# Cross-attention over 128 batches: the third block of the value products shared by two batches, the value products moved within a slot, and another order in the prologue

## The diff under test

Three things change. The third block of two batches goes into one pass over four column groups: the even batch's call writes its own heads to column groups 0 and 1 and the odd batch's to 2 and 3 of its bank, and the odd batch's call does only two blocks. The copy of an odd batch therefore reads its third block from the other bank, and the bank is free only when both batches are copied. In slot 4 the value products come right behind the scores, ahead of the key job 2 of the next group, and the copies on ScalarE are put in the same order; in slot 1 the first transpose of the values goes before the second part of the transposes. In the prologue VectorE sums unit 0 before the third small copy, ScalarE copies key bank 0 before it rounds x, and the DMA of unit 0 is issued before the stores of the small keys and the loads for the next group.

```diff
@@ -279,6 +279,17 @@
                     if live(b + 2, B):
                         load_res(b + 2, s % 2)
 
+            def move(g, u, half):
+
+                n = g * NU + u
+                at = half * UH // 2
+                if half == 0:
+                    sp.wait_ge(scaled, n + 1)
+
+                after(sp, tr_filled, NCH * (n - 1) + NCH // 2 * (half + 1))
+                sp.dma_start(probs_r[:, at:at + UH // 2, :].bitcast(fp32), probs[:, u * UH + at:u * UH + at + UH // 2, :])\
+                  .then_inc(moved[half], 16)
+
             def load_w(dst, s, which, loaded):
 
                 sp.dma_start(dst[:, :, which * C:(which + 1) * C],
@@ -308,6 +319,8 @@
             sp.dma_start(wo_raw[0:CT, 2, :], wo[2 * P:C, :]).then_inc(w_o_loaded, 16)
             sp.wait_ge(pads_made, N_PADS)
             sp.dma_start(wo_raw[CT:CT + 1, 2, :], bo.rearrange("(a c) -> a c", a=1)).then_inc(w_o_loaded, 16)
+            move(0, 0, 0)
+            move(0, 0, 1)
             sp.wait_ge(small_freed, N_SMALL)
             for i in range(2):
                 load_res(i, i)
@@ -315,17 +328,6 @@
             sp.dma_start(small_scr[2:G].rearrange("g p n -> p g n"),
                          small_all[:, 2:G, :, :, :].rearrange("p g m b t -> p g (m b t)")).then_inc(small_rest_stored, 16)
 
-            def move(g, u, half):
-
-                n = g * NU + u
-                at = half * UH // 2
-                if half == 0:
-                    sp.wait_ge(scaled, n + 1)
-
-                after(sp, tr_filled, NCH * (n - 1) + NCH // 2 * (half + 1))
-                sp.dma_start(probs_r[:, at:at + UH // 2, :].bitcast(fp32), probs[:, u * UH + at:u * UH + at + UH // 2, :])\
-                  .then_inc(moved[half], 16)
-
             def body(g):
 
                 if not (isinstance(g, int) and g == 0):
@@ -334,8 +336,9 @@
                 if live(g + 1, G):
                     load_c(g + 1)
                     load_small(g + 1)
-                move(g, 0, 0)
-                move(g, 0, 1)
+                if not (isinstance(g, int) and g == 0):
+                    move(g, 0, 0)
+                    move(g, 0, 1)
                 finish(g - 1, 0)
                 move(g, 1, 0)
                 move(g, 1, 1)
@@ -532,11 +535,13 @@
 
                 b = g * NB + s
                 ring = ring_ps[RING.index(("pv", n, s)) % 2]
+                third = ring_ps[RING.index(("pv", n, s - s % 2)) % 2]
+                at = s % 2 * CT
                 act.wait_ge(pv_filled, b + 1)
 
                 after(act, oT_lo_made, b - 1)
                 act.activation(oT_raw[:, s % 2, 0:2, :], ring[:, 0:2 * S].rearrange("p (k s) -> p k s", k=2), ACT.Copy)
-                act.activation(oT_raw[0:CT, s % 2, 2, :], ring[0:CT, 2 * S:3 * S], ACT.Copy).then_inc(oT_copied, 1)
+                act.activation(oT_raw[0:CT, s % 2, 2, :], third[at:at + CT, 2 * S:3 * S], ACT.Copy).then_inc(oT_copied, 1)
 
             def oT_high(g, s):
 
@@ -556,9 +561,9 @@
             act.activation(ident_r[:, :], ident[:, :], ACT.Copy).then_inc(ident_r_made, 1)
             for i in range(3):
                 evacuate(0, ("q", i))
+            evacuate(0, ("kv", 0))
             for k in range(CX):
                 x_high(1, k)
-            evacuate(0, ("kv", 0))
             exponent(0, 0)
             for i in range(2):
                 act.wait_ge(w_kv_loaded[i], 16 * 2)
@@ -594,11 +599,11 @@
                     if live(g + 1, G):
                         evacuate(g + 1, ("q", 0))
                     copy_pT(g, n, 0)
+                    if live(g, G):
+                        evacuate(g, ("v", 0))
                     copy_pT(g, n, 1)
                     if live(g + 1, G):
                         c_high(g + 1, 0)
-                    if live(g, G):
-                        evacuate(g, ("v", 0))
                     copy_pT(g, n, 2)
                     if live(g, G):
                         evacuate(g, ("v", 1))
@@ -631,11 +636,11 @@
                     copy_pT(g, n, 2)
                     copy_pT(g, n, 3)
                 if n == 4:
-                    if live(g + 1, G):
-                        evacuate(g + 1, ("kv", 2))
                     if live(g, G):
                         copy_oT(g, n, 0)
                         copy_oT(g, n, 1)
+                    if live(g + 1, G):
+                        evacuate(g + 1, ("kv", 2))
                     copy_pT(g, n, 0)
                     if live(g, G):
                         oT_high(g, 0)
@@ -750,8 +755,11 @@
             reduce_max(0, 0)
             shift(0, 0)
             copy_small(1)
+            sum_up(0, 0)
+            invert(0, 0)
             copy_small(2)
-            slot(0, 0)
+            reduce_max(0, 1)
+            shift(0, 1)
             copy_small(3)
             copy_small(4)
             groups(dve, slot, 1)
@@ -896,7 +904,7 @@
                             return
                     gg = g if (kind, n) == ("pv", 4) else g - 1
                     if kind == "pv" and live(gg, G):
-                        pe.wait_ge(oT_copied, gg * NB + i + 1)
+                        pe.wait_ge(oT_copied, gg * NB + i + 2 - i % 2)
                         return
                     if kind == "y" and live(gg, G):
                         pe.wait_ge(y_made, gg * NB + i + 1)
@@ -922,14 +930,14 @@
                     return
                 at = RING.index(("pv", n, s))
                 wait_ring(g, at)
-                pe.wait_ge(job_emptied, job_count(gg, ("v", s)))
+                pe.wait_ge(job_emptied, job_count(gg, ("v", s + 1 - s % 2)))
                 pe.wait_ge(tr_copied, NCH * (gg * NU + (3 if s < 2 else 5)))
-                for k in range(3):
+                for k in range(3 if s % 2 == 0 else 2):
                     for e in range(2):
-                        for a in range(4 if k < 2 else 2):
-                            h = 8 * k + 2 * a + e
-                            buf, i = place_of(s, h)
-                            last = pe.matmul(ring_ps[at % 2][a * VW:(a + 1) * VW, k * S:(k + 1) * S], v_pad[:, s, h, :],
+                        for a in range(4):
+                            b, h = (s, 8 * k + 2 * a + e) if k < 2 else (s + a // 2, 8 * k + 2 * (a % 2) + e)
+                            buf, i = place_of(b, h)
+                            last = pe.matmul(ring_ps[at % 2][a * VW:(a + 1) * VW, k * S:(k + 1) * S], v_pad[:, b, h, :],
                                              pT[:, buf * UH + i, :], start=(e == 0), stop=(e == 1))
                 last.then_inc(pv_filled, 1)
 
@@ -992,9 +1000,9 @@
                     if live(g + 1, G):
                         query(g + 1, 0)
                     transpose_p(g, n, 0)
+                    if live(g, G):
+                        turn_values(g, 0)
                     transpose_p(g, n, 1)
-                    if live(g, G):
-                        turn_values(g, 0)
                     project(g, 1)
                     transpose_p(g, n, 2)
                     if live(g, G):
@@ -1030,10 +1038,10 @@
                         context_last(g + 1, 2)
                     transpose_p(g, n, 3)
                 if n == 4:
-                    if live(g + 1, G):
-                        context_first(g + 1, 2)
                     values(g, n, 0)
                     values(g, n, 1)
+                    if live(g + 1, G):
+                        context_first(g + 1, 2)
                     transpose_p(g, n, 0)
                     transpose_p(g, n, 1)
                     if live(g + 1, G):
```

More of the change, by code:

```diff
@@ L994, in slot @@
                     transpose_p(g, n, 0)
-                    transpose_p(g, n, 1)
                     if live(g, G):
                         turn_values(g, 0)
+                    transpose_p(g, n, 1)
                     project(g, 1)
@@ L1032, in slot @@
                 if n == 4:
+                    values(g, n, 0)
+                    values(g, n, 1)
                     if live(g + 1, G):
                         context_first(g + 1, 2)
-                    values(g, n, 0)
-                    values(g, n, 1)
                     transpose_p(g, n, 0)
```

## The program it belongs to

```python
q = _heads(hidden_states @ to_q_w)
h_txt = _sdpa(q, _heads(ehs_txt @ to_k_w), _heads(ehs_txt @ to_v_w))
h_obj = _sdpa(q, _heads(ehs_obj @ to_k_object_w), _heads(ehs_obj @ to_v_object_w))
h_oth = _sdpa(q, _heads(ehs_oth @ to_k_others_w), _heads(ehs_oth @ to_v_others_w))
h_ip = _sdpa(q, _heads(ehs_ip @ to_k_ip_w), _heads(ehs_ip @ to_v_ip_w))
out = _merge(h_txt) + _merge(h_obj) + _merge(h_oth) + _merge(h_ip)
out = out @ to_out_w + to_out_b + residual
```

## The kernel as it stood

| | before |
|---|---|
| time, median of 3 (range) | 1624.38 us (1623.32 to 1625.38) |
| profiled execution: its time / its span | 1622.33 us / 1620.5 us |
| mean granted TensorE clock | 0.991 of full speed |
| TensorE matmul busy | 1552.6 us (96%) |
| VectorE busy | 1287.6 us (79%) |
| ScalarE busy | 1132.2 us (70%) |
| GpSimd busy | 983.1 us (61%) |
| TensorE on the chain that ended last | 81% |
| transposes of probabilities, L914, mean of one | 255 ns |
| copy of four transposes to `pT`, L528, mean of one | 599 ns |
| value products, L932, x5120 | 181.7 us busy, 276 ns each |

### Its profile

The page is one execution under the profiler, slowest core; times in us unless marked ns, Lnnn a source line. Parts: engine busy times, 40 slices in busy tenths (PEclk is TensorE's granted clock), DMA queues, the critical chain, the costliest instruction groups (busy, mean ns, idle before and its releaser), DMA issues.

```text
span 1620.5 us, 45021 instructions
## 1 busy us (share of the span) xinstructions
PE 1552.6 (96%) x16248; PEld 1357.7 (84%) x16248; DVE 1287.6 (79%) x1744; ACT 1132.2 (70%) x1926; POOL 983.1 (61%) x779
## 2 busy tenths in 40 slices
PE   6979999999999999999999999999999999999996
PEld 2568888888888888888888888888888888888886
DVE  1578888888888888888888888888888888888883
ACT  1257777767777776777777777777677777777764
POOL 1356656566756657665656766665667566576643
PEclk9999999999999999999999999999999999999997
DMA  7064444455454455444444544545554543554433
GB/s 271 10 213 170 166 185 161 182 183 188 171 181 175 153 200 187 175 169 184 167 167 183 194 172 174 188 153 190 183 183 165 192 173 151 195 196 174 170 135 138
DMA packets 106592, 282.30 MB, mean 174 GB/s; under 512 B 11393, under 2 KB 56898, under 8 KB 102466
## 3 DMA queue, kind: packets, MB, share of 16 engines
q1 hardware_dynamic: 106562, 281.88, 47.3%
HBM read 90.56 MB, written 23.51 MB: 70 GB/s over the span
## 4 chain that ended last, share of the span: by engine, by line
PE 81%; ACT 9%; issue 4%; DMA 4%; SPq 2%; DVE 0%; ACTq 0%; POOL 0%; DVEq 0%
PE job_ps L817 18%; PE job_ps L795 12%; PE ring_ps L914 12%; PE s_ps L879 10%; PE ring_ps L947 8%; PE job_ps L848 5%; PE ring_ps L932 5%; DMA probs_r<-probs 3%; PE job_ps L834 3%; ACT pT L528 2%; ACT k_T L488 2%; PE job_ps L864 2%; PE ring_ps L774 2%; PE job_ps L851 2%; PE job_ps L820 1%
## 5 line engine op out<-in xcount | busy, mean ns | idle before, releaser
L398 POOL TENSOR_TENSOR probs<-probs,rl 128x1232 f32<-128x1232 f32 x320 | 579.0, 1832 | 210.1 <-DVE rl L703 210.1
L660 DVE TENSOR_REDUCE m_seg<-s_ps 128x16 f32<-128x1232 f32 x320 | 355.8, 1155 | 239.1 <-PE s_ps L879 239.1
L528 ACT ACTIVATE pT<-ring_ps 128x512 f32<-128x512 f32 x640 | 375.1, 599 | 178.5 <-PE ring_ps L914 173.9
L914 PE MATMUL ring_ps<-ident_r,probs_r 128*128 128x128 f32 x2560 | 320.7, 255 | 38.0 <-ACT oT_raw L539 16.0
L674 DVE TENSOR_TENSOR probs<-s_ps,m_seg 128x1232 f32<-128x1232 f32 x320 | 354.3, 1150 | 0.0
L692 DVE TENSOR_REDUCE l_seg<-probs 128x16 f32<-128x1232 f32 x320 | 353.2, 1148 | 0.9 <-ACT probs L512 0.9
L914 PEld LDWEIGHTS ring_ps<-ident_r,probs_r 128*128 128x128 f32 x2560 | 276.0, 145 | 78.3 <-issue 23.0
L512 ACT ACTIVATE probs<-probs 128x2048 f32<-128x2048 f32 x160 | 306.3, 1914 | 7.0 <-DVE probs L678 7.0
L817 PE MATMUL job_ps<-c,w 128*128 128x312 f32 x1860 | 304.8, 313 | 0.0
L817 PEld LDWEIGHTS job_ps<-c,w 128*128 128x128 f32 x1860 | 268.2, 188 | 20.6 <-issue 20.6
L408 POOL TENSOR_TENSOR oT<-oT_raw,oT 128x384 fp32r<-128x384 f32 x128 | 128.5, 1016 | 175.7 <-ACT oT L547 175.5
(11 more groups left out here) (67 smaller groups left out, 1556.7 us busy)
## 6 DMA issues: line engine op xcount, KB each, us to landing
probs_r<-probs SPq DMA_DIRECT2D x320, 512.0 KB, 2.9
c_in<-in_cT SPq DMA_DIRECT2D x32, 1024.0 KB, 6.0
x_raw<-in_xT SPq DMA_DIRECT2D x32, 768.0 KB, 4.3
x_res<-in_x SPq DMA_DIRECT2D x128, 160.0 KB, 2.7
out<-y_all SPq DMA_DIRECT2D x128, 160.0 KB, 3.0
small<-small_scratch SPq DMA_DIRECT2D x31, 80.0 KB, 5.6
small_scratch<-pT SPq DMA_DIRECT2D x1, 2400.0 KB, 10.8
c_few<-in_cT_small SPq DMA_DIRECT2D x1, 768.0 KB, 6.6
```

Source lines behind the costliest of these rows:

```text
L398: pool.tensor_tensor(pr[:, :, a:e], pr[:, :, a:e], r[:, :, s:s + 1].broadcast_to((P, UH, e - a)), ALU.mult)
L528: act.activation(pT[:, h:h + QH, :], ring[:, :].rearrange("p (h s) -> p h s", h=QH), ACT.Copy)\
L660: dve.tensor_reduce(m_seg[:, :, k:k + 1], s_heads[:, :, a:e], axis=AX.X, op=ALU.max).then_inc(max_reduced, 1)
L914: last = pe.transpose(ring_ps[at % 2][:, k * S:(k + 1) * S].bitcast(fp32r), probs_r[:, q * QH + k, :], ident_r[:, :])
```

## Forecast, written ahead of the run

TensorE, 96% busy, was taken to bound the kernel. Slot 4 +19, slot 1 -13, prologue -10.4 and one more us saved at the end were summed to -5 us, 1619 us; predicted 1618 us, range 1603 to 1630.

## Measured

Change in run time: +2.2%.

The changed kernel takes 1661.72 us (median of 4, 1659.73 to 1663.15) against 1624.88 us: the ratio is 1.0225, with a 95% interval of 1.0207 to 1.0242. It is 37 us slower.

What follows compares the result with a forecast made beforehand.

Steps and rivals of the forecast that it cites:

- TensorE bounds the kernel, so what it saves or waits counts almost one for one: Whole kernel: TensorE is 96% busy, so time it saves or waits was taken to count almost one for one.
- Sharing takes two rounds of 0.21 us from twelve, 27 us in all: Value products: a pair of batches drops two of twelve equal rounds, 0.43 us; over 64 pairs 27 us.
- Slot 4 gets 0.6 us longer: Slot 4: new wait 1.6 us, less 0.5 for the lost oT wait and 0.43 from sharing; 19 us over 31 groups.
- the forecast new wait of 1.6: Slot 4: ScalarE's chain of about 4.1 us against TensorE's 2.4 us of work before the last ring bank.
- The prologue gives 10.4 us: Prologue: 5.4 of the 6.9 us key wait goes, and 5 of the 7.0 us wait through the early DMA.
- The one us forecast for the end: End of the kernel: one more us saved.
- The strongest way to the other side, 1635 us: Wait behind key bank 2 is 0.4 us longer per group, and the early DMA gains only 2 us: 1635 us.
- the 7 us that slot 1 fell short: Slot 1: forecast to get 0.43 us shorter per group, 13 us in all.

## Review

### Why the prediction was wrong

The forecast was 1618 us, a gain of 6, and the kernel takes 1661.72, a loss of 37. The main cause is the new order in slot 4. ScalarE works in order and now has to empty key bank 2, 2.5 us of copies, between the filling of that bank and the copies of the first transposes, and TensorE needs those copies to get its ring banks back. TensorE stands idle for 1.30 and 0.37 us in every group, and behind about 13 of these stalls its clock falls from 2.4 to 1.2 GHz. The order alone, in the kernel before, takes 1706.59 us; the changed kernel with this order undone takes 1624.85 us.

Point by point:

- **TensorE bounds the kernel, so what it saves or waits counts almost one for one.** Right for waits: with two of the four copies of key bank 2 left out, 0.96 us per group, slot 4 went from 10.24 to 9.28 us. Wrong for savings: with the old order in slot 4 the 0.43 us saved there all went into a longer wait.
- **Sharing takes two rounds of 0.21 us from twelve, 27 us in all.** As work this was right: the products of a pair take 2.39 us, not 2.81, and 155.1 us in all, not 181.7. The Trainium skill says under "TensorE: Matmul & The Clock Gate", Part 3, that products in different column groups run at the same time; the trace agrees, as a half-filled block took as long as a full one before, and the shared block, with 7 to 8 weight loads in 0.1 us, is as dense as the others. As time it hung on the order of slot 4. With the old order, sharing and the new order in slot 1 make the kernel 15 us slower (1624.85 us against 1610.0 with the prologue alone), in the main because a ring bank is free only when both batches are copied: the wait for these copies grows from 0.5 to 1.5 us a group. With the new order no job waits long for these copies, and slot 4 takes 10.24 us with sharing against 10.65 without. In slot 1 only 0.2 of the 0.43 us stay; the trace has waits for ScalarE and VectorE there of 0.2 to 0.4 us each, and this part was not tried by itself.
- **Slot 4 gets 0.6 us longer.** This term had the right mechanism and the wrong size: it is 1.05 us longer. ScalarE's chain from the filled bank was forecast at 4.1 us and measured at 4.1 (from 360.15 to 364.20 us in the trace of the changed kernel), and the idle time listed, 1.67 us, is the forecast new wait of 1.6. The slip is in taking idle time for the whole loss. From start to start TensorE's work between is 2.2 us, not 2.4, and 0.2 of it is done before the chain starts, so the stall costs about 2.1 us, not 1.6. The reason is that the end of the last product before a stall, which otherwise lies under the next one, is laid bare: key job 3 counts 1.40 us instead of the 1.12 from its start to the next in the kernel before (842.38 to 843.50 us). Over 31 groups the term comes to 33 us, not 19.
- **The clock.** This is the step that failed most: it was not in the sum at all, nor in the case named as the strongest for the other side. With the stall filled by useless products the kernel takes 1639.46 us at a clock of 0.995, 22 us less than the changed kernel with its clock of 0.977, while slot 4 stays at 10.23 us. The Trainium skill describes one kernel with such a loss, in "TensorE: Matmul & The Clock Gate" under "A second HAM failure mode" (HAM is its name for what grants the clock): it cycles through PSUM banks, is idle for a little between groups of products, and swings between the two clock levels. This trace agrees: the waits are for banks of the ring, and the falls come right behind them. But not every such wait does it: with the old order in slot 4 TensorE waits 1.49 us for a ring bank in each group, and the clock does not fall.
- **The prologue gives 10.4 us.** Right in kind, and too small: 14 us (1610.0 us with it alone, against 1624.24). The 6.9 us wait for the first keys became 1.4, as forecast. The 7.0 us wait for the first probabilities went, with a wait of 2.7 us for a copy in its place, so it gave 4.3 where 5 was forecast. What was left out is again the clock, 0.85 from 20 to 40 us before and 1.00 there with the prologue alone, 3 us. The one us forecast for the end did not come: from the start of the third last set of score products to the end of the span the changed kernel takes 62.6 us against 60.6.
- **The strongest way to the other side, 1635 us.** It had the right place and the right size for the stall, 0.4 us more behind key bank 2 in each group, where slot 4 is 0.45 over its forecast. It had neither the clock, 22 us, nor the 7 us that slot 1 fell short, and the gain of the early DMA did not shrink to its 2 us.

The sum as measured: slot 4 +33, slot 1 -6, the clock in the groups +22, the prologue -10 to -14, the end +2, which is +37 to +41, against 37 between the medians and 41 between the profiled executions.

### What to carry to other kernels

On an engine that is 96% busy, count what a new order does to the engine that empties its banks: walk that engine's queue from the moment a bank is filled, and take TensorE's work between from start to start. If the walk ends in a new stall that comes back in every group, put a price on the clock beside the stall; here it was 22 us beside 33. A saving in products that makes a bank wait for two copies instead of one can cost more than it saves, so look first at what ends last in that slot. And try the parts of a change apart: the prologue alone, at 1610.0 us, is the fastest of these kernels that compute the whole result.

### What the runs showed of the hardware

How often the clock fell followed the stall in slot 4, but not by the length of one wait alone. With waits of 1.30 and 0.37 us it fell about 13 times in the middle of the run, with 1.30 and 0.36 us and unshared products about 22 times, with 0.82 and 0.36 us about 6 times, and with 0.35 and 0.36 us not at all. With a single wait of 1.49 us per group, in the kernel with the old order and shared products, it did not fall either. What tells that single wait from the pair, and what makes 22 falls of 13 with the same two waits, is not settled by these runs. Each of these falls lasted some 3.4 us and made the slot 0 behind it 1.5 us longer (10.5 us against 8.98), whatever the length of the stall before it.
